# Turning the last LSTM states on TensorE straight from the state buffer, without a gathered copy

## The chip, the cores and the metric

One core of one Trainium2 chip runs the whole program. The metric is the device time of one execution in microseconds (us). The profile comes from one further execution of the same kernel.

## What the reference computes

The input `x` is 64 batches of 128 steps of 128 features, and `adj` is a 128x128 adjacency matrix. Cut to what matters:

```python
h = relu(adj @ (x @ Wg0 + bg0)); h = relu(adj @ (h @ Wg1 + bg1))    # per batch
for p in range(1, 5):                    # four LSTMs, over windows of p steps
    nw = 128 // p
    last = lstm_last(Wih[p-1], Whh[p-1], ..., windows of p steps of h)
    h[:, arange(nw) * p + (p - 1), :] = last        # written back into h
x1 = layernorm(x + h)
q, k, v = split(x1 @ W)                  # 4 heads of 32
out = layernorm(x1 + softmax(q k^T / sqrt(32) + mask(adj)) v)
```

## The kernel before

Everything between the LSTM and the attention passes through one buffer in SBUF, `state`. It holds `h` transposed: the partition is the feature k, and the free axis is (step t, batch b), 128 x 64 floats, with b innermost. Two neighbouring steps of one batch are therefore 64 floats, or 256 bytes, apart. The LSTM wants this layout: a job of it takes a window of steps for 32 batches, and the 32 batches lie side by side.

The attention wants the other orientation, with the step on the partition, and goes in groups of 4 batches (`GB = 4`, 16 groups). So a group's states are transposed on TensorE (`turn_states`, four 128x128 fp32 transposes with the identity, the profile's L671) into a PSUM bank. VectorE adds `x` to it (`residual1`, L1114), takes the statistics (L1093, L1101), GpSimd makes the reciprocal root (`rstd_1`, L472 and L474), VectorE normalises (`norm1`, L1132) and TensorE transposes the result again (`turn_x1`, L681) for keys, queries and values (L693, L701, L712). Then come masks (L726), scores (L737), the row maximum on VectorE (`maximum`, L1088), the exponentials on ScalarE (L938), transposes of the probabilities (L751) with their copies (L947), the products with v (L764), the transposes of the outputs (`turn_outputs`, L773) and their scaling on VectorE (`scale`, L1163). In a transpose the operand that is turned is the stationary one, read by the weight load; the identity is the moving one.

In the kernel before, `turn_states` does not read `state`. GpSimd first copies a group's four batches into a buffer `hg`, of which there are two, with the step innermost (`gather_state`, L465). TensorE waits for that copy (`hg_done`), and GpSimd waits for the transposes of two groups earlier (`hgT_mm`) before it overwrites a buffer.

Each engine runs its own instruction list, written out by hand and in order; semaphores tie the lists together. The order around the change is this. The LSTM is a list of jobs in bodies (`lstm_schedule`). A job is, in turn: TensorE's products for four gates, four gate activations on ScalarE (L904), the product of forget gate and cell on GpSimd (L452), the products and sum on VectorE (L1068, L1071), the tanh on ScalarE (L907), and the hidden state on VectorE (L1076), which is then split into two parts (L1080, L1082). The last body has six jobs, called J0 to J5 here, and the first groups of the attention are woven into it by `between(n)`, which follows job n on every engine. On GpSimd that is:

```python
if n == -1: pool.wait_ge(hid_done, HALF_JOBS); gather_state(0, 0)
if n == 0:  gather_state(1, 1)
if n == 1:  rstd_1(0, 0); gather_state(2, 0)
if n == 2:  rstd_1(1, 1); gather_state(3, 1)
if n == 3:  rstd_1(2, 0); gather_state(4, 0)
```

so that the forget product of J2 stands behind `gather_state(2, 0)` in GpSimd's list, that of J3 behind `gather_state(3, 1)`, and that of J4 behind `gather_state(4, 0)`. On VectorE `first_half(0)` (residual, statistics of group 0) follows J1, `norm1(0)` and `first_half(1)` follow J2, `norm1(1)` and `first_half(2)` follow J3, and `norm1(2)` follows J4. On TensorE `turn_states(0)` follows J1, `turn_states(1)` follows J2, `turn_x1(0)` and `turn_states(2)` follow J3, keys, queries and `turn_x1(1)` follow J4, and values and `turn_states(3)` follow J5.

After that, `attention_schedule` runs body(g) for g = 0 to 17. TensorE's body ends with the scores of group g + 1, `turn_states(g + 4)` and the transposes of the probabilities of head 3; the next body begins with `turn_outputs`. VectorE's body begins with `residual1(g + 3)`, `scale(g - 2)` and the maximum of head 1. GpSimd's body adds `x1` (L487), makes the second normalisation (L495) and both reciprocal roots, and ends with `gather_state(g + 5)`. So groups 0 to 3 are turned inside the LSTM's last body, and groups 4 to 15, twelve of them, in the attention.

Of the kernel before, what the change touches and what calls it, by code (L numbers as in the profile page):

```python
# [29 lines left out]
BATCH, STEPS, DIM = 64, 128, 128  # L30
P = 128
GB = 4
GROUPS = BATCH // GB
# [80 lines left out]
BODIES, ALL_JOBS, ALL_GATES = all_jobs()  # L114

HALF_JOBS = 1 + next(j.number for body in BODIES for j in body if (j.p, j.step, j.pair, j.side) == (MAX_SKIP, MAX_SKIP - 1, PAIRS[MAX_SKIP] // 2 - 1, 1))


def reach(engine, semaphore, count):

    if not isinstance(count, int) or count > 0:
        engine.wait_ge(semaphore, count)


def build(nc, x, adj, Wg0, bg0, Wg1, bg1, Wih, Whh, bih, bhh, Wqkv, out):
# [3 lines left out]
    with ExitStack() as ctx:  # L129
        def sem(name):  # L130
            return ctx.enter_context(nc.semaphore(name))

        def sb(stack, name, shape, dtype=F32):
            return stack.enter_context(nc.sbuf_tensor(name, shape, dtype))


        bank = ctx.enter_context(nc.psum_tensor("bank", [P, 8, 512], F32))


        ident = sb(ctx, "ident", [P, P])  # L140
# [4 lines left out]
        state = sb(ctx, "state", [P, STEPS, BATCH])  # L145
        gate_bias = sb(ctx, "gate_bias", [P, 4 * MAX_SKIP])

        def weights(stack, name, p):
# [10 lines left out]
        early_mem.close()  # L159


        hg = [sb(ctx, f"hg{q}", [P, GB, STEPS]) for q in range(2)]
        y = [sb(ctx, f"y{q}", [P, GB, DIM]) for q in range(2)]
        x1_first = sb(ctx, "x1_first", [P, FIRST * GB, DIM])
        x1T = [sb(ctx, f"x1T{q}", [P, GB * STEPS]) for q in range(2)]
# [100 lines left out]
        cell_done, tanh_done, hid_done, hid_hi_done, hid_split, last_hi_done, last_split = (  # L266
            sem(s) for s in ("cell_done", "tanh_done", "hid_done", "hid_hi_done", "hid_split", "last_hi_done", "last_split"))

        hg_done, hgT_mm, y_done, bn1_done, mv1_done, rstd1_done, x1_done = (
            sem(s) for s in ("hg_done", "hgT_mm", "y_done", "bn1_done", "mv1_done", "rstd1_done", "x1_done"))  # L270
        x1T_mm, x1T_done, q_mm, q_done, k_mm, k_done, v_mm, v_done = (
            sem(s) for s in ("x1T_mm", "x1T_done", "q_mm", "q_done", "k_mm", "k_done", "v_mm", "v_done"))
        oT_done, o_mm, rden_done, scaled_done, z_done, bn2_done, mv2_done, rstd2_done, res_done = (
# [14 lines left out]
        def group_rows(buffer, g):  # L288

            return buffer[:, :, bass.ds(g * GB, GB)]  # L290

        def columns(buffer, p):

            return buffer[:, 0:SPAN[p] * HALF].rearrange("k (w b) -> k w b", b=HALF)
# [11 lines left out]
        TOKEN_BANK, VALUE_BANK, PT_BANK, S_BANK = 0, 1, (2, 3), (4, 5, 6, 7)  # L306

        HGT_BANK = {0: TOKEN_BANK, 1: PT_BANK[0], 2: PT_BANK[1]}
# [10 lines left out]
        def batch(b):  # L319
            return slice(b * P, (b + 1) * P)  # L320
# [36 lines left out]
        def by_vector(g):  # L357

            return g >= GROUPS - 2

        def exists(g):

            return not isinstance(g, int) or 0 <= g < GROUPS
# [51 lines left out]
        @block.gpsimd  # L415
        def _(pool):
            pool.memset(ident[:], 0.0).then_inc(zeroed, 1)
            pool.wait_ge(zeroed, 1)
            pool.affine_select(out=ident[:], in_=ident[:], compare_op=ALU.not_equal, fill=1.0, base=0,
                               pattern=[[-1, P]], channel_multiplier=1).then_inc(ident_made, 1)  # L420

            pool.memset(minus_half[:], -0.5).then_inc(half_made, 1)
            pool.memset(eps[:], EPS).then_inc(half_made, 1)
            pool.wait_ge(half_made, 2)


            def pass1_hi(g, q):
                if not exists(g):
                    return
                pool.wait_ge(hid1_done, g + 1)  # L430
                pool.tensor_copy(group_rows(state_hi, g), group_rows(state, g)).then_inc(hid1_hi_done, 1)  # L431

            def pass1_lo(g, q):
                if not exists(g):
                    return
                pool.wait_ge(hid1_hi_done, g + 1)
                pool.tensor_tensor(group_rows(state_lo, g), group_rows(state, g), group_rows(state_hi, g).bitcast(F32),
                                  ALU.subtract).then_inc(pass1_done, 1)

            def graph_body(g, q):  # L440
                pass1_hi(g - 4, q)
                pass1_lo(g - 4, q)

            graph_schedule(pool, graph_body)

            def job(j):

                if j.step == 0:
                    return
                c = columns(cell[j.side], j.p)  # L450
                pool.wait_ge(gate_done, j.gates + 1)
                pool.tensor_tensor(c, columns(gate[j.turn][GATE_F], j.p), c, ALU.mult).then_inc(kept_done, 1)  # L452
                if j.step == j.p - 1 and j.p < MAX_SKIP:
                    full, hi, lo = (window(s, j) for s in (state, state_hi, state_lo))
                    pool.wait_ge(hid_done, j.number + 1)
                    pool.tensor_copy(hi, full).then_inc(last_hi_done, 1)
                    pool.wait_ge(last_hi_done, j.lasts + 1)
                    pool.tensor_tensor(lo, full, hi.bitcast(F32), ALU.subtract).then_inc(last_split, 1)

            def gather_state(g, q):  # L460

                if not exists(g):
                    return
                reach(pool, hgT_mm, g - 1)
                pool.tensor_copy(hg[q][:], state[:, :, bass.ds(g * GB, GB)].rearrange("k t b -> k b t")).then_inc(hg_done, 1)  # L465

            def rstd(g, q, mv, mv_done, var, var_done, rstd, rstd_done):

                if not exists(g):
                    return  # L470
                pool.wait_ge(mv_done, g + 1)
                pool.tensor_tensor(var[q][:], mv[q][:, :, 1], eps[:], ALU.add).then_inc(var_done, 1)  # L472
                pool.wait_ge(var_done, g + 1)
                pool.tensor_tensor(rstd[q][:], var[q][:], minus_half[:], ALU.pow).then_inc(rstd_done, 1)  # L474

            def rstd_1(g, q):
                rstd(g, q, mv1, mv1_done, var1, var1_done, rstd1, rstd1_done)

            def rstd_2(g, q):
                rstd(g, q, mv2, mv2_done, var2, var2_done, rstd2, rstd2_done)  # L480

            def add_x1(g, q):
                if not exists(g) or by_vector(g):
                    return
                pool.wait_ge(scaled_done, g + 1)
                pool.wait_ge(x1_done, g + 1)
                pool.tensor_tensor(z[q][:], z[q][:], x1_of(g), ALU.add).then_inc(z_done, 1)  # L487

            def norm2(g, q):
                if not exists(g) or by_vector(g):  # L490
                    return
                pool.wait_ge(rstd2_done, g + 1)
                reach(pool, stored[q], g * 8 - 8 * q)
                for b in range(GB):
                    last = pool.tensor_scalar(res[q][:, b, :], z[q][:, b, :], mv2[q][:, b, 0:1], rstd2[q][:, b:b + 1],  # L495
                                              ALU.subtract, ALU.mult)
                last.then_inc(res_done, 1)

            def between(n):
                if n == -1:  # L500
                    pool.wait_ge(hid_done, HALF_JOBS)
                    gather_state(0, 0)
                if n == 0:
                    gather_state(1, 1)
                if n == 1:
                    rstd_1(0, 0)
                    gather_state(2, 0)
                if n == 2:
                    rstd_1(1, 1)
                    gather_state(3, 1)  # L510
                if n == 3:
                    rstd_1(2, 0)
                    gather_state(4, 0)

            lstm_schedule(pool, job, between)
            pool.wait_ge(hid_done, ALL_JOBS)

            def body(g, q):
                r = (q + 1) % 2
                add_x1(g - 2, q)  # L520
                norm2(g - 3, r)
                rstd_1(g + 3, r)
                rstd_2(g - 2, q)
                gather_state(g + 5, r)

            attention_schedule(body)


        @block.tensor
        def _(pe):  # L530
# [130 lines left out]
            def turn_states(g, q):  # L661
                if not exists(g):
                    return
                pe.wait_ge(hg_done, g + 1)

                if g > FIRST:
                    pe.wait_ge(x1T_done, g - 1)
                if g == FIRST:
                    pe.wait_ge(q_done, 1)
                for b in range(GB):  # L670
                    mm = pe.transpose(bank[:, HGT_BANK.get(g, TOKEN_BANK), batch(b)], hg[q][:, b, :], ident[:])  # L671
                mm.then_inc(hgT_mm, 1)

            def turn_x1(g, q):
# [578 lines left out]
```

## Time and profile before

| | |
|---|---|
| device time, 3 runs | 502.33, 502.46 and 503.87 us, median 502.46 |
| the profiled execution | 504.36 us, of which the span of its instructions is 502.6 us |
| TensorE matmul busy | 464.4 us, 92% of the span |
| VectorE, ScalarE busy | 366.7 and 370.4 us, 73% and 74% |
| GpSimd busy | 226.1 us, 45% |
| granted TensorE clock, mean | 0.975 of full speed |

The graph layers and the first LSTM take roughly the first 110 us of the profiled span, the other three LSTMs lie up to about 334 us, and the attention fills the rest. Shares of busy time are means over these stages; times given as a moment, such as 303.40, are microseconds from the start of the span.

### The profile page before, as it was taken

The page shows a single profiled execution, that of the slowest core. Times are in us where ns is not written, and L with a number is a line of the kernel's source. Part 1 is how long each engine was busy: PE and PEld are TensorE (multiplying, and loading weights), DVE is VectorE, ACT ScalarE, POOL GpSimd, SP SyncE. Part 2 cuts the span into 40 slices and gives each one's busy share as a digit, 9 for nine tenths or more (in the row PEclk, how much of TensorE's full clock was granted, in tenths as well). Part 3 has the DMA queues.
Part 4 walks back from the last instruction along what each step waited for, and adds up shares of the span by engine and source line. Part 5 has one row for each costly group of instructions (what it writes and reads, how often), then busy time and mean ns, then how long its engine had stood idle before and what let it go on. Part 6 is the DMA issues. An engine that isn't in the chain of part 4 may idle for free.

```text
span 502.6 us, 9624 instructions
## 1 busy us (share of the span) xinstructions
PE 464.4 (92%) x3268; PEld 373.6 (74%) x3268; DVE 366.7 (73%) x779; ACT 370.4 (74%) x998; POOL 226.1 (45%) x250
## 2 busy tenths in 40 slices
PE   5899999989999999999999997968999999999952
PEld 5789989867787899998888786646767677676641
DVE  1657887877777877877655685477889889888545
ACT  2578888886686667676765752288999999999980
POOL 0013343363354433342522234412478878867661
PEclk9989999999999999999999998989999999999985
DMA  7401211100000000000000001000011311210112
GB/s 193 119 25 42 63 42 42 44 0 1 0 0 2 0 2 0 1 1 1 0 1 1 0 2 41 22 22 23 22 44 43 85 44 46 65 44 22 35 31 63
DMA packets 28393, 15.49 MB, mean 31 GB/s; under 512 B 928, under 2 KB 27840, under 8 KB 28352
## 3 DMA queue, kind: packets, MB, share of 16 engines
q1 hardware_dynamic: 28000, 14.81, 10.6%
q8 instruction: 23, 0.38, 0.3%
q10 hardware_dynamic: 352, 0.15, 0.1%
q14 instruction: 18, 0.15, 0.1%
HBM read 10.76 MB, written 4.19 MB: 30 GB/s over the span
## 4 chain that ended last, share of the span: by engine, by line
PE 71%; DVE 9%; ACT 9%; issue 3%; POOL 3%; SPq 2%; DMA 1%; POOLq 0%; ACTq 0%; DVEq 0%
PE bank L538 14%; PE bank L539 14%; PE bank L540 14%; ACT probs L938 5%; PE bank L751 4%; PE bank L737 3%; PE bank L764 3%; PE bank L693 3%; PE bank L712 3%; PE bank L569 2%; PE bank L559 2%; PE bank L549 2%; PE bank L701 2%; PE bank L726 2%; PE bank L671 1%
## 5 line engine op out<-in xcount | busy, mean ns | idle before, releaser
L904 ACT ACTIVATE gate<-bank,gate_bias 128x512 f32<-128x512 f32 (+1 forms) x182 | 112.7, 667 | 13.1 <-PE bank L540 12.0
L938 ACT ACTIVATE probs<-bank,neg_max 128x128 f32<-128x128 f32 x256 | 91.6, 385 | 8.2 <-DVE neg_max L1088 7.6
L907 ACT ACTIVATE cell_tanh<-cell 128x512 f32<-128x512 f32 (+1 forms) x50 | 30.6, 613 | 68.1 <-DVE cell L1071 61.8
L538 PE MATMUL bank<-state_hi,wih_lo 128*128 128x512 f32 (+1 forms) x182 | 71.4, 392 | 0.0
L540 PE MATMUL bank<-state_hi,wih_hi 128*128 128x512 f32 (+1 forms) x182 | 71.1, 391 | 0.0
L539 PE MATMUL bank<-state_lo,wih_hi 128*128 128x512 f32 (+1 forms) x182 | 71.1, 391 | 0.0
L452 POOL TENSOR_TENSOR cell<-gate,cell 128x512 f32<-128x512 f32 (+1 forms) x32 | 42.9, 1340 | 61.6 <-ACT gate L904 61.4
L938 ACT ACTIVATION_READ_ACCUMULATOR probs<-bank,neg_max 128x1 f32 x256 | 56.9, 222 | 0.0
L538 PE MATMUL bank<-hid_hi,whh_lo 128*128 128x512 f32 (+1 forms) x128 | 49.2, 384 | 0.2 <-DVE hid_lo L1082 0.2
L539 PE MATMUL bank<-hid_lo,whh_hi 128*128 128x512 f32 (+1 forms) x128 | 49.1, 384 | 0.0
L540 PE MATMUL bank<-hid_hi,whh_hi 128*128 128x512 f32 (+1 forms) x128 | 48.8, 381 | 0.0
L1088 DVE TENSOR_REDUCE neg_max<-bank 128x4 f32<-128x512 f32 x64 | 42.3, 682 | 7.6 <-PE bank L737 7.6
L431 POOL CAST state_hi<-state (+1 forms) x16 | 13.0, 814 | 75.6 <-DVE state L1036 75.6
L495 POOL TENSOR_SCALAR res<-z,mv,rstd 128x128 f32<-128x128 f32 x56 | 43.9, 801 | 0.1
L751 PE MATMUL bank<-ident,probs 128*128 128x128 f32 x256 | 39.7, 279 | 4.3 <-ACT probsT L947 2.6
L1076 DVE TENSOR_TENSOR hid<-gate,cell_tanh 128x512 f32<-128x512 f32 (+1 forms) x32 | 26.1, 816 | 21.7 <-ACT cell_tanh L907 21.7
L751 PEld LDWEIGHTS bank<-ident,probs 128*128 128x128 f32 x256 | 29.4, 141 | 16.8 <-issue 11.2
L538 PEld LDWEIGHTS bank<-state_hi,wih_lo 128*128 128x128 f32 x182 | 34.5, 190 | 6.8
L539 PEld LDWEIGHTS bank<-state_lo,wih_hi 128*128 128x128 f32 x182 | 34.5, 190 | 6.8
L540 PEld LDWEIGHTS bank<-state_hi,wih_hi 128*128 128x128 f32 x182 | 34.4, 189 | 6.9
L865 ACT ACTIVATE gate<-bank,gate_bias 128x512 f32<-128x512 f32 x48 | 32.7, 687 | 7.0 <-PE bank L540 6.7
L947 ACT COPY probsT<-bank 128x512 f32<-128x512 f32 x64 | 37.1, 619 | 0.2 <-PE bank L751 0.2
(116 smaller groups left out, 1066.3 us busy)
## 6 DMA issues: line engine op xcount, KB each, us to landing
xr<-in_x SPq DMA_DIRECT2D x32, 256.0 KB, 2.8
out_dram<-res SPq DMA_DIRECT2D x16, 256.0 KB, 2.4
state<-in_L_gnn_Whh SPq DMA_DIRECT2D x1, 768.0 KB, 11.3
wqkv<-in_L_gnn_W SPq DMA_DIRECT2D x1, 192.0 KB, 6.9
wg<-in_L_gnn_Wg ACTq DMA_DIRECT2D x2, 64.0 KB, 2.6
bg_rows<-in_L_gnn_bg SPq DMA_DIRECT2D x2, 64.0 KB, 4.7
adj_nat<-in_adj SPq DMA_DIRECT2D x1, 64.0 KB, 2.0
b_raw<-in_L_gnn_bih ACTq DMA_DIRECT2D x1, 8.0 KB, 3.4
```

The costliest lines, as they stand in the source:

```text
L452: pool.tensor_tensor(c, columns(gate[j.turn][GATE_F], j.p), c, ALU.mult).then_inc(kept_done, 1)
L495: last = pool.tensor_scalar(res[q][:, b, :], z[q][:, b, :], mv2[q][:, b, 0:1], rstd2[q][:, b:b + 1], ALU.subtract, ALU.mult)
L538: pe.matmul(out_bank, lo, x_hi, start=first, stop=False)
L539: pe.matmul(out_bank, hi, x_lo, start=False, stop=False)
L540: return pe.matmul(out_bank, hi, x_hi, start=False, stop=last)
L751: mm = pe.transpose(bank[:, PT_BANK[h % 2], batch(b)], probs[h][:, b, :], ident[:])
L865: act.activation(gate1[q][n][:], bank[:, GATE1_BANK[n], :], GATE_FUNCTION[k], bias=gate_bias[:, k:k + 1]).then_inc(gate1_done, 1)
L904: act.activation(columns(gate[j.turn][k], p), columns(bank[:, j.banks + k, :], p), GATE_FUNCTION[k], bias=gate_bias[:, 4 * (p - 1) + k:4 * ...
L907: act.activation(columns(cell_tanh[j.turn], p), columns(cell[j.side], p), ACT.Tanh).then_inc(tanh_done, 1)
L938: e = act.activation(probs[h][:, b, :], bank[:, S_BANK[h], batch(b)], ACT.Exp, bias=neg_max[:, h, b:b + 1], accum_out=den[q][:, b * HEADS ...
L947: act.copy(probsT[:, h, :], bank[:, PT_BANK[h % 2], :]).then_inc(pT_done, 1)
L1088: dve.tensor_reduce(neg_max[:, h, :], bank[:, S_BANK[h], :].rearrange("i (b j) -> i b j", b=GB), AX_X, ALU.max, negate=True).then_inc(max_ ...
```

## The change

GpSimd's `gather_state`, the buffers `hg` and the semaphore `hg_done` are dropped. The transposes read `state` themselves, one batch at a time, so that their weight loads step through SBUF at 256 bytes from one column to the next. They wait for the LSTM job after which the group's half of the batches is final.

```diff
-        hg = [sb(ctx, f"hg{q}", [P, GB, STEPS]) for q in range(2)]
...
-            def gather_state(g, q):
-
-                if not exists(g):
-                    return
-                reach(pool, hgT_mm, g - 1)
-                pool.tensor_copy(hg[q][:], state[:, :, bass.ds(g * GB, GB)].rearrange("k t b -> k b t")).then_inc(hg_done, 1)
-
...
             def between(n):
-                if n == -1:
-                    pool.wait_ge(hid_done, HALF_JOBS)
-                    gather_state(0, 0)
-                if n == 0:
-                    gather_state(1, 1)
                 if n == 1:
                     rstd_1(0, 0)
-                    gather_state(2, 0)
                 if n == 2:
                     rstd_1(1, 1)
-                    gather_state(3, 1)
                 if n == 3:
                     rstd_1(2, 0)
-                    gather_state(4, 0)

             lstm_schedule(pool, job, between)
-            pool.wait_ge(hid_done, ALL_JOBS)

             def body(g, q):
...
                 rstd_2(g - 2, q)
-                gather_state(g + 5, r)
...
             def turn_states(g, q):
                 if not exists(g):
                     return
-                pe.wait_ge(hg_done, g + 1)
+
+                pe.wait_ge(hid_done, HALF_JOBS if g < GROUPS // 2 else ALL_JOBS)
...
                 for b in range(GB):
-                    mm = pe.transpose(bank[:, HGT_BANK.get(g, TOKEN_BANK), batch(b)], hg[q][:, b, :], ident[:])
+                    mm = pe.transpose(bank[:, HGT_BANK.get(g, TOKEN_BANK), batch(b)], state[:, :, g * GB + b], ident[:])
                 mm.then_inc(hgT_mm, 1)
```

## Rows read from the trace of the kernel before

**Rows 1.** The page: the chain that ended last, share of the span by engine.
```profile
PE 71%; DVE 9%; ACT 9%; issue 3%; POOL 3%; SPq 2%; DMA 1%; POOLq 0%; ACTq 0%; DVEq 0%
```

**Rows 2.** Windows: stretch, its length, then busy us and instruction count of each engine.
```profile
305.00:310.00 5.00, 2.28 (x11) 1.53 (x9) 3.49 (x9) 2.94 (x5) 0.64 (x1) 1.00 0.00 0
...
360.00:460.00 100.00, 96.62 (x1126) 70.08 (x1123) 87.88 (x305) 95.58 (x403) 80.11 (x103) 1.00 0.18 49
```

**Rows 3.** Chain that ended last, in order of time, last LSTM body: start, us, what.
```profile
303.40 0.99 POOL hg L465
304.39 1.26 POOL cell L452
...
323.96 1.05 POOL hg L465
```

**Rows 4.** Timeline, last LSTM body, J0 to J2: start, us, engine, line, operation, count.
```profile
290.11 1.62 POOL L465 COPY hg<-state 128x512 f32<-128x512 f32 x1
290.74 1.53 DVE L1071 TENSOR_TENSOR cell<-cell,in_cell 128x512 f32<-128x512 f32 x1
293.21 2.68 ACT L904 ACTIVATE gate<-bank,gate_bias 128x512 f32<-128x512 f32 x4 [0.27 <-PE bank L540]
294.16 1.67 DVE L1082 TENSOR_TENSOR hid_lo<-hid,hid_hi 128x512 fp32r<-128x512 f32 x1
295.75 0.68 DVE L1068 TENSOR_TENSOR in_cell<-gate 128x512 f32<-128x512 f32 x1
...
299.27 2.69 ACT L904 ACTIVATE gate<-bank,gate_bias 128x512 f32<-128x512 f32 x4 [1.45 <-PE bank L540]
299.66 0.68 DVE L1114 TENSOR_TENSOR y<-bank,xr 128x512 f32<-128x512 f32 x1
```

**Rows 5.** Timeline, end of the attention's first body.
```profile
342.12 1.17 PE L737 MATMUL bank<-keys,queries 32*128 32x128 f32 x32
342.15 1.09 POOL L465 COPY hg<-state 128x512 f32<-128x512 f32 x1
342.23 1.86 DVE L1132 TENSOR_SCALAR x_rest<-y,mv,rstd 128x128 f32<-128x128 f32 x4 [0.20 <-POOL rstd L474]
...
344.01 0.68 DVE L1088 TENSOR_REDUCE neg_max<-bank 128x4 f32<-128x512 f32 x1
```

**Rows 6.** Timeline, one body of the steady attention, from `norm1` to head 1's exponentials.
```profile
371.63 1.02 DVE L1132 TENSOR_SCALAR x_rest<-y,mv,rstd 128x128 f32<-128x128 f32 x4
...
372.91 0.66 PE L671 MATMUL bank<-ident,hg 128*128 128x128 f32 x4
...
373.40 0.60 PE L751 MATMUL bank<-ident,probs 128*128 128x128 f32 x4
...
373.84 0.60 PE L773 MATMUL bank<-ident,oT 128*128 128x128 f32 x4
...
374.47 0.69 DVE L1163 TENSOR_TENSOR z<-bank,rden 128x512 f32<-128x512 f32 x1
...
375.08 0.68 DVE L1088 TENSOR_REDUCE neg_max<-bank 128x4 f32<-128x512 f32 x1
375.16 0.60 ACT L947 COPY probsT<-bank 128x512 f32<-128x512 f32 x1
...
375.79 0.37 ACT L938 ACTIVATE probs<-bank,neg_max 128x128 f32<-128x128 f32 x1
```

**Rows 7.** One line's instructions: weight loads of `turn_states`, ns min/median/max.
```profile
L671 PEld LDWEIGHTS bank<-ident,hg x64: 137/142/231, 294.8 to 450.6; 128*128 128x128 f32 x64
```

**Rows 8.** Groups by line and shape: busy us, mean ns of one.
```profile
L465 POOL COPY hg<-state 128x512 f32<-128x512 f32 x16 | 18.6, 1162 | 2.8 <-DVE state L1076 2.8
...
L1036 DVE TENSOR_TENSOR state<-gate,cell_tanh 128x512 f32 x12 | 13.0, 1080 | 0.0
...
L1076 DVE TENSOR_TENSOR state<-gate,cell_tanh 128x512 f32<-128x512 f32 x12 | 8.3, 692 | 8.4 <-ACT cell_tanh L907 8.4
...
L456 POOL CAST state_hi<-state 128x512 fp32r<-128x512 f32 x8 | 4.9, 613 | 30.2 <-DVE state L1076 30.2
```

More of the change, by code:

```diff
@@ L267, in build @@
             sem(s) for s in ("cell_done", "tanh_done", "hid_done", "hid_hi_done", "hid_split", "last_hi_done", "last_split"))
-        hg_done, hgT_mm, y_done, bn1_done, mv1_done, rstd1_done, x1_done = (
-            sem(s) for s in ("hg_done", "hgT_mm", "y_done", "bn1_done", "mv1_done", "rstd1_done", "x1_done"))
+        hgT_mm, y_done, bn1_done, mv1_done, rstd1_done, x1_done = (
+            sem(s) for s in ("hgT_mm", "y_done", "bn1_done", "mv1_done", "rstd1_done", "x1_done"))
         x1T_mm, x1T_done, q_mm, q_done, k_mm, k_done, v_mm, v_done = (
```

## The prediction, made before the run

> **What bounds the kernel now.** I read the page's chain first. Its shares [rows 1] say that TensorE carries 71% of the path and GpSimd only 3%; 3% of the span is 15 us, though, and the GpSimd copies that the change drops total 18.6 us [rows 8]. So the question is where a copy lies on the path, and shares can't tell. The windows give the stages [rows 2]: in the steady attention, 360 to 460, TensorE is busy 96.6% and ScalarE 95.6% of the time, and GpSimd 80.1%, which is not a bound; from 305 to 310, in the LSTM's last body, TensorE is busy for only 2.28 of 5 us. Something else sets the pace there. The chain in order of time shows what [rows 3]: three copies of `hg` (the first and the last stand in the rows, the second is at 313.69), each directly ahead of a forget product (L452) in GpSimd's list. Last I read the timeline of that body [rows 4], of the attention's first body [rows 5] and of one steady body [rows 6], to see what waits for what.
>
> **What the removal of the copies gives.** Five copies (groups 0 to 4) stand inside the last LSTM body.
>
> Copies 2, 3 and 4 lie on the chain for 0.99, again 0.99 and 1.05 us [rows 3]. VectorE has long done its part and waits for the forget product, which stands behind the copy only by its place in the list. Without them the product starts that much earlier: 3.03 us.
>
> Copy 1 does harm without being waited for. It runs from 290.11 to 291.73, and VectorE's sum L1071, which reads two SBUF operands as it does, takes 1.53 us [rows 4] against 0.69 us for such an operation with nothing beside it (L1076) [rows 8]. That makes J0 0.84 us late. What of it reaches the path is read one job on. J0's late L1082 starts at 294.16, takes 1.67 us and ends at 295.83; that holds up J1's L1068, which starts at 295.75 (neighbours overlap slightly). J1's third gate is ready at 293.21 + 3 x 0.67 = 295.22, so with J0 out of the way L1068 starts at about 295.24, 0.51 us earlier, and so does all that follows in J1 up to the residual at 299.66 [rows 4]. I count 0.50 us. J2's gates at 299.27 wait for TensorE and don't move, but the chain from J1 to J2's forget product runs over VectorE's residual and statistics, so it does. Copy 0 only precedes a stretch in which TensorE is the bound; I count nothing for it.
>
> Does TensorE become the bound instead? It works without a gap up to about 307, then idles; in 305 to 310 it is idle for 2.72 us [rows 2]. Ahead of that gap 0.50 + 0.99 = 1.49 us go, less than 2.72, so TensorE still waits afterwards. I take it that the later gaps behave alike.
>
> After the LSTM, one place is left. In the attention's first body the copy starts at 342.15, beside `norm1` (L1132, four instructions), which takes 1.86 us, against 1.02 for the same four with no copy beside most of them, at 371.63 [rows 6]. The maximum L1088 starts only at 344.01, though the scores ended at 342.12 + 1.17 = 343.29 [rows 5]. Without the copy `norm1` ends at 342.23 + 1.02 = 343.25 and the maximum is bound by the scores: 0.72 us.
>
> In the steady bodies I count nothing. GpSimd's 80% falls by about a tenth of the time, but no wait of another engine there names the copy: it is the last thing in GpSimd's body and serves a group one body ahead.
>
> The gains sum to 3.03 + 0.50 + 0.72 = 4.25 us. The new wait costs nothing: the job it names ended before every `turn_states` concerned, and TensorE waited for J1's gates already.
>
> **What the strided weight load costs.** The trace has no weight load with such a step. Four transposes pass in 0.44 us (373.40 to 373.84) [rows 6], 0.11 us each, and a weight load takes 142 ns from start to end [rows 7], so the loads run nearly end to end: a load that takes longer lengthens the four directly. Bounds from both sides. From below: TensorE may fetch one fp32 column per step whatever the distance, and then the cost is 0. From above, two operations that do step by 256 bytes: VectorE's write L1036 takes 1080 ns against 692 for the same operation writing runs of 32 (L1076), 0.76 ns for each of 512 elements; GpSimd's read L465 takes 1162 ns against 613 (L456), 1.07 ns an element [rows 8]. At 128 columns that is 97 to 137 ns a load, 0.39 to 0.55 us for four. These rows are other engines, one is a write and the other a read by a slow processor, so I don't transfer them without more: the GpSimd figure may be its own addressing, and the VectorE one is of a store. A load needs only one element in 0.86 ns (110 ns / 128). I take 0 as the likeliest, by a small margin, and keep 0.55 for the range.
>
> Where does that cost fall? In a steady body the four transposes at 372.91 are followed in order by those of L751 and L773, which end near 374.44; VectorE's scaling starts at 374.47, the maximum of head 1 at 375.08, and head 1's exponential at 375.79. ScalarE's copy ahead of that exponential ran from 375.16 to 375.76, and where ScalarE waits for nothing its next instruction starts about 0.1 before such an end, so ScalarE itself was ready at about 375.65: TensorE's list leads by 0.14 us [rows 6]. So a slower `turn_states` goes into the period in full. It does so in 12 groups, 4 to 15. Groups 0 to 2 lie where TensorE has slack or runs ahead of the chain, and group 3's delay is small or hidden. Every 0.1 us for a group of four costs 1.2 us of the kernel; the break-even is 4.25 / 12 = 0.354 us a group, 89 ns a load.
>
> The Trainium skill speaks against the change: its page "SBUF — State Buffer", under Specifications, says that SBUF lines are 16 bytes, that full bandwidth wants at least two hits in a line, and that each crossing to a new line is penalised. Here every column is on a new line. [...]
>
> **Forecast.** 0 for the loads and -4.25 for the copies. The profiled execution is 504.36 us (span 502.6, so 1.76 outside it), 1.9 above the median of the three runs; the sum is a difference and I apply it to the median: 502.46 - 4.25 = 498.2 us. Own range 497.2 to 499.4, for copy 0, the 0.14 us and what the neighbours' overlap hides.
>
> **Rivals.**
> - *The load doubles.* Each weight load pays its 107 to 110 ns again, 0.43 us for four, 12 times: +5.2 us, net +0.9, 503.4 us. For it: the two strided rows. Against it: neither is TensorE, and its port may be built for one element a step. With a partial penalty (0.1 to 0.3 us a group) the time is 499.4 to 501.8.
> - *Slower than before.* The same place, a steady body's path from scores to head 1's exponential, but at GpSimd's price per element: 0.55 us a group, +6.6, net +2.3, 504.8 us. It decides from 0.48 us a group on ((4.25 + 1.5) / 12), 120 ns a load, because 1.5 us, 0.3% of the time, is about what a measurement of this kernel can tell from no change.
> - *The dropped copies were hidden anyway.* If TensorE's product stream takes over as soon as the copies go, only what precedes the first gap counts: 1.5 us, plus 0.7 in the first body, 500.3 us. Against it: the 2.72 us of idle time.
>
> **How the numbers follow.** Loads free, gain as summed: 0.45. Partial penalty, or part of the gain hidden: 0.12. Doubling: 0.23. GpSimd's price or worse: 0.18. A gain above 5 us: 0.02. Faster by over 0.3% (below 500.95): the first and the last, and 0.07 of the second, 0.54. Within 0.3%: 0.05 of the second, and 0.20 of the doubling, 0.25. Slower: the rest, 0.21. The range runs from 497.2, the bottom of my own, to 504.8, where the dearest bound ends.
>
> **What would show it.** In the changed kernel: L671's weight load still near 142 ns and the four transposes 0.49 us ahead of L751 (first step); no POOL copy, and the forget products of J2 to J4 directly behind L474 (second); L1071 of J0 at about 0.7 us; the first maximum of group 1 about 4.2 us earlier than 344.01; the steady period, start of one L671 group to the next, unchanged. I'd be wrong if that period grew by 0.35 us or more, or if the forget products started earlier but ScalarE's gates then waited for TensorE.

## The result and the profile after

The changed kernel takes 501.61 us (median of 18 runs), the kernel before 504.03 us in the 18 runs beside it; the ratio is 0.9948, with a 95% interval of 0.9933 to 0.9962. By that ratio the change is worth 0.5%, 2.6 us (1.9 to 3.4). The forecast was 498.2 us, 0.85% below the three runs shown then. Direction and place were right, the size was not: of the 3.4 us of the miss, 1.6 are the median of before, which more runs put at 504.03, and the rest is a term of the sum.

The two profiled executions are 502.6 and 498.6 us long, 4.0 us apart, and half of that is not the change. The LSTM's jobs run in both with the same distances, but those of the changed kernel begin about 2.07 us earlier: the tanh three jobs ahead of J0 starts at 278.26 before and at 276.19 after. Over the fourteen profiled executions of this study that start lies between 276.2 and 280.3, and from the first tanh of the program on, at 31 to 35 us, the way to it takes 244.7 to 245.1 us in all of them. So the spread arises in the first 35 us. Part of it goes with TensorE's clock: in eleven executions, that of the kernel before among them, the granted clock falls to 0.5 of full speed (1.2 of 2.4 GHz) for a stretch between 25 and 32 us; in the three that reach that tanh before 276.5 it doesn't. The windows of before and of after, columns as in [rows 2], with the clock as the first number behind GpSimd's:

```profile
25.00:30.00 5.00, 4.70 (x22) 4.03 (x22) 3.05 (x5) 3.60 (x5) 0.00 (x0) 0.67 0.06 18
25.00:30.00 5.00, 4.70 (x31) 3.97 (x30) 2.67 (x4) 4.83 (x8) 0.00 (x0) 1.00 0.01 2
```

The three are all kernels without the copies, but other executions of such kernels start late too, the changed kernel's among them (278.03 and 278.58); that the change has a part in it is not shown. All moments below are therefore also given from that tanh on:

| from the tanh three jobs ahead of J0, us | before | after | moved |
|---|---|---|---|
| tanh of J0 | 14.05 | 12.83 | -1.22 |
| tanh of J1 | 18.93 | 18.45 | -0.48 |
| tanh of J2 | 28.21 | 26.86 | -1.35 |
| tanh of J3 | 38.49 | 36.16 | -2.33 |
| tanh of J4 | 48.83 | 45.47 | -3.36 |
| transposes of group 5 | 75.28 | 71.22 | -4.06 |
| transposes of group 15 | 172.11 | 170.02 | -2.09 |

The gain grows to 4.06 us up to the steady attention, and 2 us of it are given back there, evenly. The critical chain of the changed kernel, in order of time, answers to [rows 3]: the copies are gone, and the forget product follows the reciprocal root.

```profile
299.19 0.22 POOL var L464
...
299.48 1.48 POOL rstd L466
300.96 1.27 POOL cell L451
...
309.25 1.01 POOL rstd L466
310.26 1.27 POOL cell L451
...
318.56 1.01 POOL rstd L466
319.57 1.27 POOL cell L451
```

The timeline of the same body on VectorE and ScalarE answers to [rows 4]: J0's sum (L1054) takes 0.69 us instead of 1.53, J0's L1065 has left the way when J1's third gate comes, so L1051 of J1 starts at 293.19, right at that gate (291.15 + 2.02), and the residual of group 0 at 297.11.

```profile
288.30 0.69 DVE L1054 TENSOR_TENSOR cell<-cell,in_cell 128x512 f32<-128x512 f32 x1
...
290.87 0.69 DVE L1065 TENSOR_TENSOR hid_lo<-hid,hid_hi 128x512 fp32r<-128x512 f32 x1
293.19 0.69 DVE L1051 TENSOR_TENSOR in_cell<-gate 128x512 f32<-128x512 f32 x1 [1.62 <-ACT gate L887]
...
297.11 0.68 DVE L1097 TENSOR_TENSOR y<-bank,xr 128x512 f32<-128x512 f32 x1
...
299.38 0.69 DVE L1051 TENSOR_TENSOR in_cell<-gate 128x512 f32<-128x512 f32 x1 [0.27 <-ACT gate L887]
```

At the end of the LSTM there is a gain that no copy stands beside. In the kernel before the granted clock is 0.5 of full speed from 330.45 to 333.86, after 5 us in which TensorE was busy for 2.55; the masks and most of the scores of group 0 lie in that stretch, and the first maximum waits for them. In the changed kernel the clock stays full there. Windows and timeline, before and then after, the second window laid as far ahead of J5's tanh as the first:

```profile
330.45:333.86 3.41, 3.41 (x31) 1.96 (x33) 2.52 (x6) 1.57 (x4) 0.00 (x0) 0.50 0.02 5
330.60 1.91 PE L726 MATMUL bank<-mask,ident_bf 128*128 128x512 bf16 x4
332.44 1.83 PE L737 MATMUL bank<-keys,queries 32*128 32x128 f32 x32
334.35 0.69 DVE L1088 TENSOR_REDUCE neg_max<-bank 128x4 f32<-128x512 f32 x1 [0.65 <-PE bank L737]
...
325.02:328.43 3.41, 2.36 (x39) 1.50 (x38) 2.68 (x7) 1.59 (x4) 0.00 (x0) 1.00 0.02 5
325.25 1.03 PE L709 MATMUL bank<-mask,ident_bf 128*128 128x512 bf16 x4
326.21 1.17 PE L720 MATMUL bank<-keys,queries 32*128 32x128 f32 x32
328.19 0.68 DVE L1071 TENSOR_REDUCE neg_max<-bank 128x4 f32<-128x512 f32 x1
```

J5's tanh starts at 332.35 before and at 326.92 after. So the way from it to the first maximum takes 2.00 us before and 1.27 after, 0.73 less.

At the end of the attention's first body, which answers to [rows 5], `norm1` takes 1.02 us instead of 1.86, and the maximum starts when the scores end (336.48 + 1.17 = 337.65).

```profile
336.30 1.02 DVE L1115 TENSOR_SCALAR x_rest<-y,mv,rstd 128x128 f32<-128x128 f32 x4
...
336.48 1.17 PE L720 MATMUL bank<-keys,queries 32*128 32x128 f32 x32
...
337.72 0.69 DVE L1071 TENSOR_REDUCE neg_max<-bank 128x4 f32<-128x512 f32 x1 [0.39 <-PE bank L720]
```

In a steady body, timeline again, as in [rows 6], the four transposes start at 377.05 and the next ones at 377.74: 0.69 us, where before it was 373.40 - 372.91 = 0.49. VectorE now visibly waits for `turn_outputs` (L756), by 0.18 us, and the exponentials of head 1 stand behind it.

```profile
377.05 0.85 PE L654 MATMUL bank<-ident,state 128*128 128x128 f32 x4
...
377.74 0.60 PE L734 MATMUL bank<-ident,probs 128*128 128x128 f32 x4
...
378.17 0.60 PE L756 MATMUL bank<-ident,oT 128*128 128x128 f32 x4
...
378.81 0.69 DVE L1146 TENSOR_TENSOR z<-bank,rden 128x512 f32<-128x512 f32 x1 [0.18 <-PE bank L756]
...
379.42 0.68 DVE L1071 TENSOR_REDUCE neg_max<-bank 128x4 f32<-128x512 f32 x1
```

The weight loads of that line, ns min/median/max, against the median of 142 in [rows 7]:

```profile
L654 PEld LDWEIGHTS bank<-ident,state x64: 219/254/262, 292.7 to 446.6; 128*128 128x128 f32 x64
```

From one group's transposes to the next it is 9.88 us after and 9.68 before. The window 360 to 460 (columns as in [rows 2]) shows GpSimd 10.6 us less busy, with no effect on the others' pace:

```profile
360.00:460.00 100.00, 97.28 (x1088) 70.27 (x1088) 87.53 (x293) 93.66 (x398) 69.49 (x92) 1.00 0.18 49
```

### The profile page after: what moved, and what is told of

The parts are those of the page before. It is cut to its first block, busy times and chain, and to the rows that moved or that the text cites. A ratio compares the mean times of both kernels' runs of the same rounds, so it can differ in the third digit from the quotient of the medians.

```text
span 498.6 us, 9607 instructions
## 1 busy us (share of the span) xinstructions
PE 462.6 (93%) x3268; PEld 372.2 (75%) x3268; DVE 364.2 (73%) x779; ACT 370.2 (74%) x998; POOL 208.2 (42%) x234
## 4 chain that ended last, share of the span: by engine, by line
PE 72%; ACT 11%; DVE 8%; issue 3%; SPq 2%; POOL 2%; DMA 1%; POOLq 0%; ACTq 0%; DVEq 0%
PE bank L520 14%; PE bank L521 14%; PE bank L522 14%; ACT probs L921 7%; PE bank L734 4%; PE bank L720 3%; PE bank L747 3%; PE bank L676 3%; PE bank L541 2%; PE bank L531 2%; PE bank L551 2%; PE bank L695 2%; PE bank L684 2%; PE bank L654 2%; PE bank L709 2%
## 5 line engine op out<-in xcount | busy, mean ns | idle before, releaser
L430 POOL CAST state_hi<-state (+1 forms) x16 | 13.0, 814 | 73.6 <-DVE state L1019 73.6
```

## The experiments

**Which half costs, which half gains.** Three kernels take the change apart; a fourth is the changed kernel beside them. The first keeps everything of the change except the distance between the floats of a weight load:

```diff
-  pe.transpose(bank[...], state[:, :, g * GB + b], ident[:])
+  pe.transpose(bank[...], state[:, 2 * (g * GB + b):2 * (g * GB + b) + 2, :].rearrange("k t b -> k (t b)"), ident[:])
```

> The changed kernel, but each transpose reads 128 floats that lie side by side in the state buffer (other values, so the output is not the reference's); order, waits and dropped copies as in the changed kernel. Theory S (the step of 256 bytes in the weight load is all that lengthens the steady period): weight load back to about 142 ns, steady period back from 9.88 to 9.68 us, total 12 x 0.20 = 2.4 us below the changed kernel, ratio to the kernel before about 0.991. Rival W (the new wait or the lost pacing by GpSimd lengthens the period): the load falls to 142 ns but the period stays at 9.88, ratio about 0.995.

The second keeps everything of the kernel before and changes only the operand:

```diff
-  pe.transpose(bank[...], hg[q][:, b, :], ident[:])
+  pe.transpose(bank[...], state[:, :, g * GB + b], ident[:])
```

> The kernel before with only the operand of the transposes changed: they read the state buffer with the step, while GpSimd still makes all its copies and TensorE still waits for them. Theory S: period 9.88 us, the last LSTM body as in the kernel before with its three copies on the chain, total 12 x 0.20 = 2.4 us slower than before, ratio about 1.005. Rival W: the period stays at 9.68 and the ratio at 1.000. If the load slows only where GpSimd leaves the buffer alone or the other way round, the period lies elsewhere.

The third mixes the two: strided and without a copy where the copies stood on the path, copied where they were hidden. `DIRECT` is 5, and the copies of groups 1 to 4 go as that of group 0 does.

```diff
             def between(n):
-                if n == -1:
-                    pool.wait_ge(hid_done, HALF_JOBS)
-                    gather_state(0, 0)
...
             pool.wait_ge(hid_done, ALL_JOBS)
+            gather_state(DIRECT, 1)
+            gather_state(DIRECT + 1, 0)
...
-                gather_state(g + 5, r)
+                if g >= 2:
+                    gather_state(g + 5, r)
...
-                    mm = pe.transpose(bank[...], hg[q][:, b, :], ident[:])
+                    mm = pe.transpose(bank[...], state[:, :, g * GB + b] if g < DIRECT else hg[q][:, b, :], ident[:])
```

> Groups 0 to 4 are read with the step and have no copy; groups 5 to 15 are copied by GpSimd as before, the first two copies right behind the LSTM, the others in their old places from the third attention body on. Theory S with the gain of the copies as read (4.2 us, all in front of the steady bodies): period 9.68, turn of group 5 as early as in the changed kernel, total 4.1 us below before and about 2 us below the changed kernel, ratio about 0.992. Rival G (part of the gain came from a freer GpSimd in the steady bodies): less than that, ratio 0.994 to 0.996.

> The changed kernel itself, on the same chip as the other three, to compare them with: ratio to before about 0.995, as read from the traces (4.3 us gained ahead of the steady bodies, 2.2 us lost in them).

| | weight load, median ns | distance of groups | tanh of J4 | group 5 | group 15 | ratio to before, 95% |
|---|---|---|---|---|---|---|
| before | 142 | 9.68 | 48.83 | 75.28 | 172.11 | |
| changed, again | 254 | 9.88 | 45.47 | 71.22 | 170.03 | 0.9965 (0.9940 to 0.9989) |
| neighbouring floats | 140 | 9.68 | 45.32 | 70.91 | 167.76 | 0.9904 (0.9871 to 0.9938) |
| stride only | 254 | 9.87 | 48.90 | 75.40 | 174.14 | 1.0051 (1.0025 to 1.0076) |
| mixed | 254 and 140 | 9.68 | 45.46 | 71.21 | 168.04 | 0.9940 (0.9916 to 0.9965) |

The two lines that decide, the first from the neighbouring-floats kernel, the second from the stride-only kernel (weight loads of the line of `turn_states`, ns min/median/max):

```profile
L654 PEld LDWEIGHTS bank<-ident,state x64: 137/140/144, 294.9 to 446.5; 128*128 128x128 f32 x64
```

```profile
L671 PEld LDWEIGHTS bank<-ident,state x64: 220/254/262, 296.2 to 454.2; 128*128 128x128 f32 x64
```

In the table "distance of groups" is that of two steady groups' transposes, and the moments are us from the tanh three jobs ahead of J0. Theory S holds on every count: the distance of the groups goes with the operand alone, whatever waits and copies stand around it. The new wait and a less loaded GpSimd change nothing in the steady bodies. Without the copies group 5 comes 75.28 - 70.91 = 4.37 us earlier when the load is contiguous. Of that, 3.51 are there at J4's tanh and still at J5's, 0.73 are the way from J5's tanh to the first maximum (1.27 us in this kernel as well), where the clock was half before, and 0.13 lie in the first body. The stride-only kernel keeps the three copies on its chain, which is its whole pace there:

```profile
304.80 0.99 POOL hg L465
...
315.10 1.01 POOL hg L465
...
325.40 1.05 POOL hg L465
```

The mixed kernel has both: group 5 as early as the changed kernel, and 9.68 from there on, 1.99 us ahead of the changed kernel at group 15. Rival G falls with it. Its first timing could not place it against the changed kernel, so both ran once more together.

> The mixed kernel once more, beside the changed kernel on one chip. By the traces it lies 4.2 us below the kernel before, ratio 0.9917, and 1.8 to 2.2 us below the changed kernel. If the freer GpSimd of the changed kernel were worth something that the traces hide, the two would lie within 1 us.

> The changed kernel, as the neighbour of the mixed one: ratio to before 0.9950 to 0.9965, about 2 us above the mixed kernel.

Mixed: 499.64 us, ratio 0.9912 (0.9881 to 0.9942). Changed: 501.93 us, 0.9966 (0.9945 to 0.9987). The traces repeated the first ones to within 0.13 us at every mark. The mixed kernel beats both others.

**Is it the copy's place or its company?** In the kernel before, the three copies were moved behind the forget products they stood in front of.

```diff
                 if n == 2:
+                    gather_state(2, 0)
                     rstd_1(1, 1)
-                    gather_state(3, 1)
                 if n == 3:
+                    gather_state(3, 1)
                     rstd_1(2, 0)
-                    gather_state(4, 0)
+                if n == 4:
+                    gather_state(4, 0)
```

> The kernel before with the copies of groups 2, 3 and 4 moved in GpSimd's list behind the forget products of J2, J3 and J4, and nothing else: every copy and the contiguous read stay. Theory O (the copies cost by their place in the list): about 3.0 us less, ratio 0.994, less whatever the moved copy now does to VectorE's sum beside it. Rival C (a copy costs by sharing SBUF reads with VectorE's two-operand operations, wherever it stands): the sum L1071 beside it takes 1.5 us rather than 0.7 and about 0.8 us of each 1.0 come back, so that 0.6 to 1.0 us are gained, ratio 0.998 to 0.999.

Ratio 0.9989 (0.9969 to 1.0010). The tanhs of J2, J3 and J4 moved by -0.19, -0.41 and -0.66 us only, 0.2 for each copy moved. The timeline of J2 shows why: the copy now starts with the product's end, and VectorE's sum L1072, waiting for that product too, meets it.

```profile
302.92 1.28 POOL L452 TENSOR_TENSOR cell<-gate,cell 128x512 f32<-128x512 f32 x1
304.14 1.09 POOL L465 COPY hg<-state 128x512 f32<-128x512 f32 x1
304.30 1.48 DVE L1072 TENSOR_TENSOR cell<-cell,in_cell 128x512 f32<-128x512 f32 x1 [2.52 <-POOL cell L452]
```

1.48 us instead of 0.69, three times (1.49, 1.46 and 1.50 in the chain): what the list gives back, the company mostly takes. Theory O is right for the copies where they stood, rival C for where they were put.

Group 5 did come 1.42 us earlier in this kernel, 0.76 of it after J4. Nearly all of that, 0.73, is the way from J5's tanh to the first maximum: 1.27 us here, since this execution has the full clock at the end of the LSTM. Of the fourteen profiled executions only two, of the kernel before and of the stride-only kernel, have the half clock there, and they take 2.00 and 2.04 us; the other twelve take 1.27. The first body still has its copy beside `norm1`, as the timeline shows, in order of start:

```profile
340.28 1.07 POOL L465 COPY hg<-state 128x512 f32<-128x512 f32 x1
340.58 1.63 DVE L1133 TENSOR_SCALAR x_rest<-y,mv,rstd 128x128 f32<-128x128 f32 x4
340.75 1.17 PE L738 MATMUL bank<-keys,queries 32*128 32x128 f32 x32
342.13 0.68 DVE L1089 TENSOR_REDUCE neg_max<-bank 128x4 f32<-128x512 f32 x1
```

From the first maximum to this one, the first of group 1, it is 9.65 us, against 9.66 in the kernel before and 9.53 in the changed kernel. So where the clock is full, that copy costs 0.12 to 0.13 us.

**What the load pays for.** One kernel gave each steady group another step between the floats of its weight loads, a second one more steps and other places in the buffer.

```diff
+STEP = {5: 1, 6: 2, 7: 3, 8: 4, 9: 5, 10: 8, 11: 16, 12: 32, 13: 63, 14: 64, 15: 1}
...
+                flat = state[:].rearrange("k t b -> k (t b)")
+                flat[:, 0:P * step].rearrange("k (t s) -> k t s", s=step)[:, :, b % step]
```

> The changed kernel, but each steady group reads the state buffer with another step between the 128 floats of a weight load: groups 5 to 15 with 1, 2, 3, 4, 5, 8, 16, 32, 63, 64 and 1 floats (other values, so the output is not the reference's). Theory L (a line of 16 bytes has to serve at least two columns of a load; beyond that every column costs the same): about 142 ns at steps 1 and 2, more at 3, about 254 ns from step 4 on, flat to 64, and 63 like 64; the distance from a group's turn to the next one 9.68 or 9.88 us accordingly. Rival D (the cost grows with the distance, or hangs on a power of two): a slope from 4 to 64, or 63 cheaper than 64.

> As the kernel with several steps, with others: groups 5 to 15 read with steps of 48, 56, 60, 62, 64, 64 (another first float), 32 (in the second half of the buffer), 31, 1 (at its end), 2 (in its second half) and 64 floats (other values, so the output is not the reference's). In the first such kernel any step from 2 to 32 made the load 192 to 212 ns, 63 made it 222 and 64 made it 256. Theory N (the distance itself counts above some 128 bytes): a rise from 48 to 62, and 64 the same at every first float. Rival K (64 alone is special, a conflict of equal low address bits): 48, 56, 60 and 62 near 195 to 222, and only the 64s near 255. Rival A (it is where in the buffer the load reaches): step 32 in the second half differs from step 32 in the first (193 ns).

| step, floats | 1 | 2 | 3 | 4 | 5 | 8 | 16 | 32 | 63 | 64 |
|---|---|---|---|---|---|---|---|---|---|---|
| load, median ns | 141 | 208 | 202 | 212 | 202 | 197 | 196 | 193 | 222 | 256 |
| to the next group, us | 9.68 | 9.77 | 9.76 | 9.78 | 9.76 | 9.75 | 9.74 | 9.74 | 9.80 | 9.89 |

| second kernel | 31 | 48 | 56 | 60 | 62 | 64, first float 0 | 64, first float 32 | 64, first float 60 | 32, far half | 2, far half | 1, at the end |
|---|---|---|---|---|---|---|---|---|---|---|---|
| load, median ns | 214 | 196 | 192 | 206 | 209 | 254 | 256 | 255 | 196 | 208 | 140 |

Two rows of the first kernel, steps 2 and 32 (weight loads, ns min/median/max):

```profile
L662 PEld LDWEIGHTS bank<-ident,state x4: 195/208/214, 358.9 to 359.3; 128*128 128x128 f32 x4
...
L662 PEld LDWEIGHTS bank<-ident,state x4: 186/193/207, 417.5 to 417.8; 128*128 128x128 f32 x4
```

Each figure is the median of four loads of one execution. Theory L fails: step 2 pays as much as step 32. Theory N fails as well: the loads of step 48 and 56 take no longer than that of step 8. The lengths do rise again from 56 to 63 floats (192 to 222), but the kernel with 65, below, has 218. So there are three prices in these kernels, for side by side (141), for anything else (192 to 222), and for 64 floats (254 to 256) at every first float tried. Rival K is what the runs show; why 64 is special they don't.

**Padding the rows.** If 64 alone is special, rows of 65 floats should give half of the loss back.

```diff
-        state = sb(ctx, "state", [P, STEPS, BATCH])
+        store = sb(ctx, "state", [P, STEPS * (BATCH + 1)])
+        state = store[:].rearrange("k (t b) -> k t b", b=BATCH + 1)[:, :, 0:BATCH]
```

> The changed kernel, with the state buffer laid out in rows of 65 floats rather than 64, so that the weight loads step by 260 bytes. Theory K (of the steps above 1, only 64 floats are special): load near 200 to 222 ns, steady period 9.75 to 9.80 instead of 9.88, turn of group 15 about 1.0 to 1.3 us earlier than in the changed kernel, ratio to before about 0.994. Rival: a step of 260 bytes is as dear as one of 256, and nothing changes; or the LSTM's own accesses to the buffer get slower with rows of 65.

> The changed kernel as the neighbour of the padded one: period 9.88, ratio to before 0.995 to 0.9965.

The load fell to 218 ns, the distance of the groups to 9.80, and group 15 stood at 169.04 instead of 169.9 to 170.0. The time did not follow: 502.31 us, ratio 0.9959 (0.9938 to 0.9979), beside 501.15 and 0.9956 (0.9938 to 0.9974) for the changed kernel. In the one profiled execution the tanh three jobs ahead of J0 came at 280.28, the latest of all, and so did the first tanh of the program, at 35.19 (31.4 to 34.7 in the others). Between the two it is 245.1 us, hardly more than the 244.7 to 245.0 of the others, so the LSTM itself is not where the time went. Operations on one group of four batches, 16 bytes a row, had become slower in the graph stage: GpSimd's cast of them (L430 in the changed kernel, L431 here) took 883 ns rather than 802 in the form that has twelve instances, and 1048 rather than 842 in the form that has four. What the padding gives in the attention may be lost there; with one execution, and a start that varies by 3 us without the padding, that is not shown.

**Two loads side by side?** Four loads of 254 instead of 142 ns should cost 0.45 us if they ran end to end, and they cost 0.20. One kernel takes the strided transposes and the contiguous ones of head 3 in turns.

```diff
+                for b in range(GB):
+                    pe.transpose(bank[:, TOKEN_BANK, batch(b)], state[:, :, t * GB + b], ident[:])
+                    pe.transpose(bank[:, PT_BANK[1], batch(b)], probs[3][:, b, :], ident[:])
```

> The changed kernel with the four strided transposes of turn_states and the four contiguous ones of turn_probs for head 3 taken in turns in the steady bodies. In the changed kernel four strided loads of 254 ns each cost only 0.20 us together. Theory F (two loads are in flight at a time, so a long one hides beside a short one): the eight take 1.0 us rather than 1.13 and the period falls from 9.88 to 9.75 to 9.80. Rival P (each strided load keeps its port busy for its own extra time, in any order): period 9.88 or more, since the turn of the states now ends later and the residual on VectorE with it.

Ratio 1.0028 (1.0005 to 1.0050), and 10.15 us from group to group. The timeline shows the starts: after a strided one (L668) the next comes 0.15 later, after a contiguous one (L671) 0.11.

```profile
378.20 0.41 PE L668 MATMUL bank<-ident,state 128*128 128x128 f32 x1
378.44 0.27 PE L671 MATMUL bank<-ident,probs 128*128 128x128 f32 x1
378.55 0.31 PE L668 MATMUL bank<-ident,state 128*128 128x128 f32 x1
378.70 0.27 PE L671 MATMUL bank<-ident,probs 128*128 128x128 f32 x1
378.81 0.31 PE L668 MATMUL bank<-ident,state 128*128 128x128 f32 x1
...
379.31 0.60 PE L773 MATMUL bank<-ident,oT 128*128 128x128 f32 x4
379.41 0.69 DVE L1113 TENSOR_TENSOR y<-bank,xr 128x512 f32<-128x512 f32 x1 [0.38 <-PE bank L668]
```

The eight take 379.31 - 378.20 = 1.11 us, in the changed kernel 378.17 - 377.05 = 1.12: the order makes no difference. Theory F falls, and the times are those of rival P; that it is a port which is kept busy, no run shows. A strided load holds up what follows by about 0.04 us, wherever it stands. The first of a run costs 0.08: its distance to the next is 0.24 us, but for contiguous loads that distance is already 0.49 - 3 x 0.11 = 0.16 [rows 6]. Together that is 0.08 + 3 x 0.04 = 0.20 us, and most of the 112 ns that a load has grown is hidden.

The recorded length of a load depends on its neighbours too. In this kernel the strided ones take 223 ns (median), though their step is 64 floats, and the contiguous ones between them 171. So the table of steps compares loads that follow their own kind. The period grew because the states' last transpose, and the residual behind it (L1113, the last row), came later.

## Why the prediction was right and wrong, step by step

- **The copies on the chain, 3.03 us.** Right. With contiguous loads J4 moved 3.02 us further than J1 (3.51 and 0.49), in the changed kernel 2.88 (3.36 and 0.48). The missing 0.14 fall on J2 and belong to the strided load: J2's gates, which wait for TensorE, come 0.14 later than with contiguous loads, VectorE's L1051 behind them (299.38) stands for longer beside GpSimd's root L466 of group 0, and that root takes 1.48 us where it took 1.35 with contiguous loads and 1.03 (L474) before. The prediction had put groups 0 to 2 where TensorE has slack.
- **Copy 1 by its company, 0.50 us.** Right: 0.48. J0 itself moved by 1.22, more than the 0.84 named: its L1068 had also been longer, 1.08 us against 0.69, beside copy 1 and a forget product that took 1.79 us instead of 1.29. J1's gates, bound by TensorE, let only 0.48 through, as the step said.
- **TensorE does not take over.** Right, with the later gaps as well: J2, J3 and J4 each moved on by a further 0.87, 0.98 and 1.03 us.
- **`norm1` in the first body, 0.72 us.** The number came out, the cause only in part, and that is luck. `norm1` takes 1.02 us and the maximum starts with the end of the scores, as said. But of the 0.86 us gained behind J5, 0.73 were gained before `norm1`, where TensorE ran at half the clock in the kernel before, and the kernel with the copies moved, which had the copy beside `norm1` and the full clock, lost only 0.12 to 0.13 to it. The two are not additive, and no execution has the half clock without the copy, so what the copy cost in the kernel before by itself stays open. The prediction did not look at the clock. Group 5 is 4.37 us earlier with a contiguous load, against 4.25 summed.
- **Nothing for GpSimd in the steady bodies.** Right: 9.68 with the copies and without them.
- **A slower `turn_states` goes into the period in full, 1.2 us of the kernel for each 0.1 us.** Right: +0.20 in the block, +0.20 in the period.
- **The strided load costs 0.** Wrong, and this is the step that failed. The sentence was "I take 0 as the likeliest, by a small margin", because a load needs only one float in 0.86 ns. The runs show 254 ns for 142, and 0.20 us for four, that is 10 x 0.20 = 2.0 us between groups 5 and 15 and 0.31 ahead of group 5 (about half of it at J2, the other half in group 4). With it the sum is -4.37 + 0.31 + 2.0 = -2.1 by the traces, and -2.6 (1.9 to 3.4) by the times.
- **The bounds, 0.39 to 0.55 us from the other engines' strided rows, and 0.43 in the doubling rival.** The sign was right, and 97 to 137 ns a load has the measured 112 in it; that the other engines' rows stand for the same cause is not shown. The mistake is the step from a load's length to the block's, "a load that takes longer lengthens the four directly": it multiplied by four, though the rows already had loads of 142 ns following each other every 110, so that their lengths overlap. Four times 112 ns would be 0.45 us, and 0.20 were measured. The partial penalty, 0.1 to 0.3 us a group and 499.4 to 501.8 us, is what happened; it got 0.12 together with another case, too little. The trace spoke for some price, by two rows, and the likeliest value should have been inside the bounds and not at their lower end.
- **The base.** The forecast stood on a median of three runs, 502.46, and 1.6 us of the absolute miss is its distance to the median of 18. The profiled executions, whose starts of the last LSTM body differ by some 3 us, show how three runs can miss by as much.

The Trainium skill, page "SBUF — State Buffer", Specifications, had spoken against the change, and in direction the trace agrees: 254 ns instead of 142. Its threshold of two hits in a line of 16 bytes is not what these runs show: with a step of 2 floats two columns share a line, and the load takes 208 ns all the same; and from 63 to 64 floats, both with a line for each column, it goes from 222 to 256.

## What to carry to other kernels

Where a hidden helper (here a copy on GpSimd) can be dropped by a dearer access on the bound engine, decide it stage by stage: drop it where its place in a list lies on the path, keep it where it is hidden; the mixed kernel took 499.64 us where all-or-nothing gave 504.11 and 501.93. A bounded but unmeasured price on the engine that sets the period deserves the middle of its bounds, since it is paid in every round. And instructions that overlap may grow by much of their length and cost only a part of it: take the distance of their starts, not their duration. Last, read the granted clock of each stretch before and after: a wait that is gone can take a stretch at half the clock with it, and its gain looks like that of whatever lies next to it.

## What the runs showed of the hardware that I had not expected

- A weight load of 128 fp32 columns takes 140 to 142 ns side by side, 192 to 222 ns at every tried step from 2 to 63 floats, and 254 to 256 ns at 64 floats (256 bytes), at four different first floats. These are loads that follow their own kind: between contiguous loads a load at 64 floats took 223 ns.
- Of the added 112 ns at 64 floats a load in a row delays the next by only 0.04 us; the first of a row by 0.08.
- In the kernel before, TensorE's granted clock was half from 330.45 to 333.86, with TensorE busy for 2.55 of the 5 us ahead of it. The masks and scores there took 1.91 and 1.83 us instead of 1.03 and 1.17, and the way to the first maximum 2.00 us instead of 1.27.
- A copy on GpSimd beside a two-operand sum on VectorE cost the sum 0.8 us each time (1.48 for 0.69), most of the 1.0 us that its removal from in front of the product gains.
